# State space layer, filling of the pipeline: the second turn's tokens and projections in the bank of the sums

### Which function is being tuned?

```python
xz = xt @ in_proj
xc, z = (xz[..., :D_INNER], xz[..., D_INNER:])        # 256 and 256 channels
xp = jnp.pad(xc, ((0, 0), (D_CONV - 1, 0), (0, 0)))
xconv = conv_b
for kk in range(D_CONV):
    xconv = xconv + conv_w[:, kk] * xp[:, kk:kk + T, :]
xc = jax.nn.silu(xconv)
dbc = xc @ x_proj
dt = jax.nn.softplus(dbc[..., :DT_RANK] @ dt_w + dt_b)
Bm = dbc[..., DT_RANK:DT_RANK + D_STATE]
Cm = dbc[..., DT_RANK + D_STATE:]
dA = jnp.exp(dt[..., None] * (-jnp.exp(A_log)))
dBx = (dt * xc)[..., None] * Bm[:, :, None, :]
# hnew = dA_t * hprev + dBx_t ; y_t = sum over the states of hnew * C_t, step by step
y = jnp.swapaxes(ys, 0, 1) + Dp * xc
y = y * jax.nn.silu(z)
return y @ out_w + out_b
```

### What does the change do?

The turn 1 now uses `ps_y` in place of `ps_0` for its tokens, its projections, its B and C and its time steps, and the tile `tap` in place of `hT` for its turned tokens. Its tokens are turned in slot (-3, 9) in place of (-2, 7), and the two products of `project_x(1, h)` are made in slots (-2, 3) and (-2, 8) in place of (-1, 0) and (-1, 2); ScalarE and VectorE follow with their own parts. Some waits that only guarded `ps_0` or `hT` no longer hold for turns 0 and 1. All other turns stay in `ps_0`.

```diff
@@ -692,6 +692,12 @@
         def pair(p):
             return 0 <= p < TURNS * V
 
+        def bank(i):
+            return ps_y if i == 1 else ps_0
+
+        def tokens_T(i):
+            return tap[:, :, :].rearrange("p q t -> p (q t)") if i == 1 else hT[:, :]
+
         def nodes(v):
             return v.rearrange("p (q t) -> p q t", q=Q)
 
@@ -887,36 +893,40 @@
             def turn_tokens(i):
                 pe.wait_ge(hin[i % 2], 16 * J * (i // 2 + 1))
                 pe.wait_ge(folded, 2)
-                pe.wait_ge(sz_ready, 2 * i)
+                if i >= 2:
+                    pe.wait_ge(sz_ready, 2 * i)
+                    pe.wait_ge(dt_read, 2 * (i - 1))
                 for g in range(G):
-                    last = pe.transpose(ps_0[:, g * P:(g + 1) * P], ht[:, i % 2, g, :], ident[:, :])
+                    last = pe.transpose(bank(i)[:, g * P:(g + 1) * P], ht[:, i % 2, g, :], ident[:, :])
                 last.then_inc(turned, 1)
 
             def project_x(i, h):
                 pe.wait_ge(hT_ready, i + 1)
                 if h == 0:
-                    pe.wait_ge(dt_read, 2 * i)
-                    pe.wait_ge(dx1_ready, max(0, i - 1))
+                    if i >= 2:
+                        pe.wait_ge(dt_read, 2 * i)
+                        pe.wait_ge(dx1_ready, i - 1)
                 else:
                     pe.wait_ge(xc_ready, 2 * i + 1)
                     pe.wait_ge(y_taken, max(0, 2 * (i - 3) + 1))
-                pe.matmul(ps_0[:, :], w_in[:, h * P:(h + 1) * P], hT[:, :], start=True, stop=True).then_inc(xc_done, 1)
+                pe.matmul(bank(i)[:, :], w_in[:, h * P:(h + 1) * P], tokens_T(i), start=True, stop=True).then_inc(xc_done, 1)
 
             def gate(i, h):
                 pe.wait_ge(xc_ready, 2 * i + 2)
                 pe.wait_ge(y_taken, max(0, 2 * (i - 3) + 2))
                 pe.wait_ge(sz_ready, 2 * i + h)
-                pe.matmul(ps_0[:, :], w_in[:, DI + h * P:DI + (h + 1) * P], hT[:, :], start=True, stop=True
+                pe.matmul(bank(i)[:, :], w_in[:, DI + h * P:DI + (h + 1) * P], tokens_T(i), start=True, stop=True
                           ).then_inc(gate_done, 1)
 
             def project_bc(i):
                 pe.wait_ge(xs_ready, 2 * i + 2)
                 pe.wait_ge(sz_ready, 2 * i + 2)
-                pe.wait_ge(hT_ready, min(i + 2, TURNS))
+                if i >= 1:
+                    pe.wait_ge(hT_ready, min(i + 2, TURNS))
                 pe.wait_ge(z_ready, max(0, i - 2))
                 for g in range(G):
                     for h in range(HV):
-                        last = pe.matmul(ps_0[:, g * 2 * S:(g + 1) * 2 * S], xs[:, i % 3, h, g * P:(g + 1) * P],
+                        last = pe.matmul(bank(i)[:, g * 2 * S:(g + 1) * 2 * S], xs[:, i % 3, h, g * P:(g + 1) * P],
                                          xp[:, h, RK:RK + 2 * S], start=(h == 0), stop=(h == HV - 1))
                 last.then_inc(bc_done, 1)
 
@@ -924,18 +934,21 @@
                 pe.wait_ge(xs_ready, 2 * i + 2)
                 if h == 0:
                     pe.wait_ge(bc_ready, i + 1)
-                    pe.wait_ge(cp_ready, i)
+                    if i >= 2:
+                        pe.wait_ge(cp_ready, i)
                 else:
                     pe.wait_ge(dt_read, 2 * i + 1)
-                    pe.wait_ge(dx0_ready, i)
+                    if i >= 2:
+                        pe.wait_ge(dx0_ready, i)
                 pe.wait_ge(folded, 4)
                 for m in range(HV):
-                    last = pe.matmul(ps_0[:, :], wdt[:, m, h * P:(h + 1) * P], xs[:, i % 3, m, :],
+                    last = pe.matmul(bank(i)[:, :], wdt[:, m, h * P:(h + 1) * P], xs[:, i % 3, m, :],
                                      start=(m == 0), stop=(m == HV - 1))
                 last.then_inc(dt_made, 1)
 
             def split_c(i):
                 pe.wait_ge(bc_ready, min(i + 2, TURNS))
+                pe.wait_ge(hT_ready, min(i + 3, TURNS))
                 pe.wait_ge(z_ready, max(0, i - 1))
                 for j in range(J):
                     for a in range(4):
@@ -1012,6 +1025,7 @@
                 pe.wait_ge(WC_ready, i * G + g + 1)
                 if g == 0:
                     pe.wait_ge(y_read, 2 * i + h)
+                    pe.wait_ge(dt_read, 4)
                 for q in range(S4):
                     for j in range(J):
                         last = pe.matmul(ps_y[j * T:(j + 1) * T, g * P:(g + 1) * P], WC[:, j, g, q, :],
@@ -1031,14 +1045,18 @@
                     sums(w // 2 - 2)
                 if unit(w - 1):
                     flip(w - 1)
-                if u in (0, 2) and turn(k + 2):
+                if u in (0, 2) and turn(k + 2) and k + 2 != 1:
                     project_x(k + 2, u // 2)
+                if k == -2 and u in (3, 8):
+                    project_x(1, u // 8)
                 if u in (1, 3) and turn(k - 1):
                     turn_sums(k - 1, u // 2)
                 if u in (4, 6) and turn(k + 2):
                     gate(k + 2, (u - 4) // 2)
-                if u == 7 and turn(k + 3):
+                if u == 7 and turn(k + 3) and k + 3 != 1:
                     turn_tokens(k + 3)
+                if k == -3 and u == 9:
+                    turn_tokens(1)
                 if u == 8 and turn(k - 1):
                     project_out(k - 1)
                 if u == 10 and turn(k + 2):
@@ -1065,8 +1083,9 @@
 
             def tokens_in(i):
                 act.wait_ge(turned, i + 1)
-                act.wait_ge(gate_done, 2 * i)
-                act.copy(hT[:, :], ps_0[:, :]).then_inc(hT_ready, 1)
+                if i >= 2:
+                    act.wait_ge(gate_done, 2 * i)
+                act.copy(tokens_T(i), bank(i)[:, :]).then_inc(hT_ready, 1)
 
             def x_in(i, h):
                 act.wait_ge(xc_done, 2 * i + h + 1)
@@ -1074,7 +1093,7 @@
                     act.wait_ge(conv_ready, 2 * (i - 1 - EARLY) + h + 1)
                 elif i >= 1:
                     act.wait_ge(conv_first, 2 * (i - 1) + h + 1)
-                act.copy(xcp[:, h, :, K - 1:], ps_0[:, :].rearrange("p (q t) -> p q t", q=Q)).then_inc(xc_ready, 1)
+                act.copy(xcp[:, h, :, K - 1:], bank(i)[:, :].rearrange("p (q t) -> p q t", q=Q)).then_inc(xc_ready, 1)
 
             def silu_x(i, h):
                 if i >= EARLY:
@@ -1089,13 +1108,13 @@
                 act.wait_ge(gate_done, 2 * i + h + 1)
                 if i >= 3:
                     act.wait_ge(y_ready, 2 * (i - 3) + h + 1)
-                act.activation(sz[:, i % 3, h, :], ps_0[:, :], ACT.Silu).then_inc(sz_ready, 1)
+                act.activation(sz[:, i % 3, h, :], bank(i)[:, :], ACT.Silu).then_inc(sz_ready, 1)
 
             def states_of_input(i):
                 act.wait_ge(bc_done, i + 1)
                 if i >= 2:
                     act.wait_ge(DB_ready, (i - 1) * G)
-                v = ps_0[:, 0:G * 2 * S].rearrange("p (g a s) -> p g a s", g=G, a=2)
+                v = bank(i)[:, 0:G * 2 * S].rearrange("p (g a s) -> p g a s", g=G, a=2)
                 step.mark(act.copy(ct[:, i % 2, :, :], v[:, :, 1, :]))
                 act.copy(bt[:, i % 2, :, :], v[:, :, 0, :]).then_inc(bc_ready, 1)
                 step.join()
@@ -1114,8 +1133,8 @@
                     act.wait_ge(dt_ready, n - 1)
                 if i >= 2:
                     act.wait_ge(dx1_done if h else dx0_done, i - 1)
-                step.mark(act.activation(e[:, h, :], ps_0[:, :], ACT.Abs, bias=dtb[:, h:h + 1]))
-                act.activation(dt[:, i % 2, h, :], ps_0[:, :], ACT.Relu, bias=dtb[:, h:h + 1]).then_inc(dt_read, 1)
+                step.mark(act.activation(e[:, h, :], bank(i)[:, :], ACT.Abs, bias=dtb[:, h:h + 1]))
+                act.activation(dt[:, i % 2, h, :], bank(i)[:, :], ACT.Relu, bias=dtb[:, h:h + 1]).then_inc(dt_read, 1)
                 step.join()
                 act.activation(e[:, h, :], e[:, h, :], ACT.Exp, scale=-1.0).then_inc(e_ready, 1)
 
@@ -1168,13 +1187,15 @@
                 if u in (5, 7) and turn(k + 2):
                     silu_z(k + 2, (u - 5) // 2)
                 if u == 8:
-                    if turn(k + 3):
+                    if turn(k + 3) and k + 3 != 1:
                         tokens_in(k + 3)
                     if turn(k + 2):
                         silu_x(k + 2, 0)
                         silu_x(k + 2, 1)
                 if u == 8 and turn(k + 1):
                     logarithms(k + 1)
+                if k == -3 and u == 10:
+                    tokens_in(1)
                 if u == 11 and turn(k + 2):
                     states_of_input(k + 2)
                 if u == 12 and turn(k + 1):
@@ -1187,8 +1208,10 @@
                     states_in(w - 1, 0)
                     if u % 2 == 0:
                         states_in(w - 1, 1)
-                if u in (0, 2) and turn(k + 2):
+                if u in (0, 2) and turn(k + 2) and k + 2 != 1:
                     x_in(k + 2, u // 2)
```

(8 more changed lines are left out.)

### What did one profiled run look like?

How to read it: one execution, slowest core, us unless ns; L and a number is a source line. 1 busy time by engine, 2 the same in 40 slices (tenths; PEclk the granted TensorE clock), 3 DMA queues, 4 the chain that set the end, 5 groups by cost and what they waited for, 6 DMA issues and landing times. The chain is left out here.

```text
span 3871.1 us, 82456 instructions
## 1 busy us (share of the span) xinstructions
PE 3157.2 (82%) x29152; PEld 2179.9 (56%) x29152; DVE 2993.0 (77%) x5896; ACT 2599.1 (67%) x5235; POOL 2375.2 (61%) x2879
## 2 busy tenths in 40 slices
PE   7999579999999999999987777688848866578486
PEld 3776346666666666666665454366636533357355
DVE  3999569999999999999998466389958763178754
ACT  4888389999999999999995210166756463077562
POOL 2899478898998988888884000168755230044850
PEclk7999689999999999999999567777768877789698
DMA  3000100000000000000000512500000013500424
GB/s 93 24 24 26 48 7 13 24 24 23 24 22 20 19 23 24 24 23 24 23 18 21 141 46 93 201 29 23 12 6 1 1 25 122 208 5 1 117 59 125
DMA packets 271006, 172.53 MB, mean 45 GB/s; under 512 B 41648, under 2 KB 249976, under 8 KB 268536
## 3 DMA queue, kind: packets, MB, share of 16 engines
q1 hardware_dynamic: 270600, 167.25, 15.1%
HBM read 116.59 MB, written 50.60 MB: 43 GB/s over the span
## 5 line engine op out<-in xcount | busy, mean ns | idle before, releaser
L1223 DVE TENSOR_TENSOR_SCAN mam_hs<-mam_dA,mam_ps_b 128x1024 f32<-128x1024 f32 x512 | 1141.6, 2271 | 83.7 <-issue 43.8
L1143 ACT ACTIVATE mam_dA<-mam_dt,mam_A 128x496 f32<-128x496 f32 x1024 | 658.7, 710 | 0.4
L1005 PE MATMUL mam_ps_h<-mam_ident,mam_hs 128*128 128x128 f32 x4096 | 548.9, 277 | 64.0 <-ACT mam_hTb L1151 36.0
L1005 PEld LDWEIGHTS mam_ps_h<-mam_ident,mam_hs 128*128 128x128 f32 x4096 | 453.3, 142 | 229.2 <-issue 150.7
L1151 ACT COPY mam_hTb<-mam_ps_h 128x512 f32<-128x512 f32 x768 | 423.7, 588 | 95.9 <-PE mam_ps_h L1005 95.9
L991 PE MATMUL mam_ps_b<-mam_DB,mam_dtxt 32*128 32x512 f32 x2048 | 292.1, 637 | 78.1 <-DVE mam_hs L1223 74.0
L1017 PEld LDWEIGHTS mam_ps_y<-mam_hTb,mam_WC 128*32 128x32 f32 x8192 | 209.0, 110 | 133.1 <-issue 124.3
L1017 PE MATMUL mam_ps_y<-mam_hTb,mam_WC 128*32 128x128 f32 x8192 | 276.7, 276 | 0.3 <-issue 0.3
L774 POOL TENSOR_TENSOR mam_cv<-mam_cv,mam_tap 128x512 f32<-128x512 f32 x180 | 238.9, 1327 | 14.1
L810 POOL TENSOR_TENSOR mam_WC<-mam_cp,mam_m 128x128 f32<-128x128 f32 x512 | 194.3, 410 | 19.9 <-POOL mam_cv L774 14.8
L1233 DVE COPY mam_hTb<-mam_ps_h 128x512 f32<-128x512 f32 x256 | 174.3, 681 | 37.3 <-PE mam_ps_h L1005 35.4
(11 more groups left out here) (721 smaller groups left out, 8280.3 us busy)
## 6 DMA issues: line engine op xcount, KB each, us to landing
moe_wg<-in_L_ffn_weight SPq DMA_DIRECT2D x32, 1024.0 KB, 8.2
rnn_xr<-x SPq DMA_DIRECT2D x23, 512.0 KB, 6.3
l1y_wh<-mode_weights SPq DMA_DIRECT2D x16, 544.0 KB, 3.8
gat_hg<-in_x SPq DMA_DIRECT2D x16, 512.0 KB, 7.2
h<-gat_out SPq DMA_DIRECT2D x32, 256.0 KB, 2.3
mam_ht<-h SPq DMA_DIRECT2D x128, 64.0 KB, 2.0
mam_hr<-h SPq DMA_DIRECT2D x128, 64.0 KB, 2.0
mam_xt<-in_x SPq DMA_DIRECT2D x128, 64.0 KB, 2.1
```

The costliest lines, as they stand in the source:

```text
L1005: last = pe.transpose(ps_h[n][:, q * P:(q + 1) * P], hs[:, w % 3, c:c + P], ident[:, :])
L1143: act.activation(dA[:, h, :, n, 1:], dt[:, i % 2, h, :].rearrange("p (q t) -> p q t", q=Q)[:, :, 1:], ACT.Exp, scale=A[:, h, n:n + 1]).the ...
L1223: dve.tensor_tensor_scan(hs[:, w % 3, :], dA[:, h, first:first + 2, :, :].rearrange("p q s t -> p (q s t)"), ps_b[:, 2 * (w % 2):2 * (w % ...
```

### How long did it take before?

| | |
|---|---|
| time, median of 3 runs | 3880.18 us (3868.65 to 3884.69) |
| the profiled execution: its own time, its span | 3872.9 us, 3871.1 us |
| last instruction of the graph attention on ScalarE | ends at 419.75 us |
| first ScalarE instruction of the state space layer | 442.71 us |
| first scan | 510.46 us |
| TensorE clock granted from 433 to 503 us, five stretches of 14 us | 0.50, 0.50, 0.70, 0.55, 0.60 of full speed |
| TensorE clock granted from 560 to 1760 us | 1.00 |
| busy from 560 to 1160 us (600 us) | DVE 566.39, ACT 551.83, PE 551.28, POOL 536.69 us |

### What was predicted before the run?

Before the first scan VectorE was taken to wait for ScalarE's decays of turn 0, behind one serial chain through a single bank. Gains of 4.95 and 3.1 us, taken as 8, gave 3880 - 8 = 3872 us, range 3862 to 3881.

### Did it help?

The kernel needs nearly the same time, 0.47% less.

| | before | after |
|---|---|---|
| time, median of 7 runs each | 3878.95 us (3868.65 to 3884.69) | 3860.86 us (3848.3 to 3867.25) |
| ratio after / before, 95% interval | | 0.9953 (0.9936 to 0.997) |
| span of the profiled execution | 3871.1 us | 3864.4 us |
| first ScalarE instruction of the state space layer | 442.71 us | 442.81 us |
| first scan | 510.46 us | 495.27 us |

The change makes the kernel faster by 18 us, or by 11.6 to 24.8 us as the interval times 3879 has it. The forecast was 8 us. The first scan starts 15.19 us sooner, not 8.

A forecast was written before the change was run, and what follows sets the result against it.

The forecast's parts named there:

- Step one: Ahead of turn 0's decays: turn 1's two products and copies move up, so the silu(z) table load starts sooner; 4.95 us.
- Steps two and three: Turn 1's two time-step products stop waiting for the copies of C (1.50 us) and of the turned steps (1.71); counted 3.1.
- Added to turn 0's own chain ... should cost about nothing: Ahead of turn 0's gates: one more transposition and two products replace the same transposition later, at about no cost.
- the scans keep the advance: Behind the first scan: later turns, paced by VectorE, keep the 8 us by which the first scan starts earlier.

### Why was the prediction wrong in its size?

The forecast was 8 us, from 3880 to 3872; the kernel became 18 us faster (3878.95 to 3860.86 us, ratio 0.9953, 0.9936 to 0.997). The main cause of what the forecast left out is TensorE's clock: in the kernel before, the products of turn 0 (the first group of sequences) ran at 1.2 GHz; in the kernel after, most of them ran at 2.4 GHz, which took 5.1 us off the way to the first scan in the first profile. Another 1.6 us there are order that the forecast had put at nothing.

- **Step one, that the table load and silu(z) of turn 1 come about 4.95 us sooner because turn 1's two products and copies have left the chain: right.** Counted from the end of turn 0's softplus, ScalarE's decays of turn 0 began after 16.52 us before and after 11.70 in the kernel after, 4.82 less.
- **Steps two and three, that turn 1's time-step products no longer wait for two copies out of the shared bank, counted as 3.1 us: the mechanism right, the size mixed with the clock.** The two places gave 1.71 + 2.13 = 3.84 us. With these two waits alone put back, the first scan came 4.06 us later, but then the second time-step product also took 3.75 us in place of 1.88. And with both waits in place but TensorE kept busy in the kernel before, ScalarE's wait for that product was 0.44 us in place of 2.04. So at the high clock much less hangs on the second wait than at the low one. All three steps together gave 8.68 us for the 8.05 counted: from turn 0's softplus to the first scan it took 35.56 us in both profiles of before and 26.87 to 26.89 in all three of after.
- **"Added to turn 0's own chain ... should cost about nothing": this step failed.** The layer's first 32.2 us, up to the end of turn 0's softplus (ScalarE's work on the time steps, the last part of turn 0's preparation ahead of turn 1's), became 25.58, 27.73 and 27.66 us: a gain of 4.5 to 6.6 us where the forecast had 0. I took every product of turn 0 at the duration that it had in the rows of before, 2.04 to 2.08 us, as if that belonged to the product. In the kernel after it was 1.10 us. The chain's seven products of turn 0 add up to 2.08 + 2.04 + 2.07 + 2.04 + 3.62 + 3.69 + 1.96 = 17.50 us before, and to 1.57 + 1.10 + 1.12 + 1.10 + 1.97 + 3.56 + 1.96 = 12.38 in the first profile of after, 5.12 less. The transposition and copy of turn 1 that no longer stand between the second silu(z) and silu(x) gain 2.35 - 0.49 = 1.86, the later first product (5.26 in place of 4.98 us after the start) loses 0.28. Together 6.70, measured 6.61. In the other two profiles, where the clock rose later, turn 1's first product still ran at 1.2 GHz and held turn 0's first gate up by 0.8 us (a pause of 1.50 us ahead of it in place of 0.69). What the whole change gives with the clock low throughout, no run shows.
- **That the clock, and not the order, makes the larger part is shown by two experiments.** Two executions of one program (turn 1's tokens early and nothing else) gave 25.48 and 31.94 us, one with turn 0's products at 1.10 and one at 2.04 us. Keeping TensorE busy with extra transpositions in the kernel before, its order untouched, took 9.9 us off the way to the first scan. The granted clock says the same: from 7 to 14 us after the layer's start it is 0.50 in both profiles of before, and 1.00, 0.65 and 0.65 in the three of after.
- **Why the change raises it: likely because TensorE works with fewer pauses, not proven.** Before, a pause of about 0.7 us for the copy stands behind each product, and the clock was low for 26 us or more in two profiles of two. In the kernel after, and in its two variants with the waits put back and with the tokens one step later, the clock was up within 12 us in five of five. It rose at two places: behind the early transposition of turn 1's tokens, which fills the pause ahead of turn 0's first product (6 us after the start, three of the six executions with it, one of them without turn 1's products), or where other work of turn 1 fills a later pause. With the early transposition alone it was one of two, and with a single burst of four extra transpositions in its place none of two. So where the rise comes is in part luck of the execution; the change makes an early one likely. The Trainium skill, "TensorE: Matmul & The Clock Gate", part 1, says that the throttled state is the default and that activity releases it; the traces agree, with 0.50 over the first 5 us of the layer in all eleven profiles without a long run of extra transpositions ahead of it, and 0.61 to 0.94 in the three with one.
- **That the scans keep the advance: right, but for 0.8 us.** In each of the three profiles of after the scans of turn 0 gave back 0.8 us, because TensorE was at the low clock again for a few us just behind the first scan (eight state transpositions took 1.97 us in place of 1.09). What the later scans add differs between executions of before by as much as it does between before and after. In the first profiles the last scan started 13.3 us sooner.
- **The time.** The first scan came 13.1 to 15.3 us sooner by the three profiles, 12.3 to 14.5 with the 0.8 given back. The interval of the time, 11.6 to 24.8 us, holds that; what its middle of 18 us has beyond it is not explained. The profiled execution of after gained only 6.7 us in all, since what follows its last scan took 1765 us in place of 1759. Over all fourteen profiles that part took 1754 to 1769 us in the kernels with turn 1's products in their old place and 1758 to 1776 in those with the new one: it scatters by as much as the whole gain, and a small effect of the change there is neither shown nor excluded.

### What carries over to other kernels?

A duration of a TensorE row holds for the clock of that row: before a product's time is put into a sum, read the granted clock of its stretch, and where it is 0.50, work out both cases. In a filling, where one engine hands each product to the next through one bank, a second independent chain in a second bank not only overlaps with the first but can bring the clock up for both. What a removed wait gives depends on the clock too: with the same wait ahead of a product in place, ScalarE waited 2.04 us for it at 1.2 GHz and 0.44 at 2.4. Where no such work is at hand, extra transpositions into an unused bank during the waits can raise the clock: on the kernel before they gave 0.9961 (0.9947 to 0.9976), about what the change gave. On top of the change they gave no more that is clear of the noise (0.9944) until a load that TensorE now waited for was moved ahead; both together gave 0.9917 (0.9901 to 0.9933), against 0.9955 (0.9939 to 0.9971) for the change alone on the same chip.

### What did the runs show of the hardware?

- The clock's rise is not fixed by the program. One program had it 6 us after the layer's start in one execution and some 30 us after it in another; the kernel after had it at 6, 12 and 12 us. The Trainium skill, in the same part of the page on TensorE, says that the chip's watching runs freely and does not begin with the kernel, so that the instant depends on where the work falls. The rows agree in that the instant differs between executions of one program, but the spread here, some 24 us where the work has pauses, is far wider than the half microsecond either way that it tells of, and no run here shows where in the watching the work fell.
- The clock fell again inside the filling: in all three profiles of after the four products of turn 0's first time steps took 3.54 to 3.56 us, and the four of the second, some 5 us later, 1.95 to 1.96.
- The same thing lies ahead of the layer. The first ScalarE instruction of the state space layer came at 442.6 to 444.1 us in eight profiles and at 432.6 to 433.3 in six, and kernels with no edit ahead of it are in both groups. The difference arises between 40 and 80 us in the filling of the graph attention: from 60 to 80 us the granted clock is 0.53 to 0.58 in each of the eight and 1.00 in each of the six. In after's first and third profile, stretches 40 to 60 and 60 to 80 us:

```profile
40.00:60.00 20.00, 14.96 (x61) 8.80 (x61) 2.94 (x12) 4.35 (x9) 3.07 (x3) 0.57 0.00 1
60.00:80.00 20.00, 18.41 (x75) 10.82 (x74) 8.77 (x18) 10.14 (x31) 7.54 (x8) 0.57 0.00 0
```

```profile
40.00:60.00 20.00, 14.58 (x64) 7.85 (x63) 4.30 (x15) 4.62 (x10) 3.07 (x3) 0.66 0.00 1
60.00:80.00 20.00, 18.48 (x163) 12.43 (x164) 13.30 (x28) 17.24 (x51) 13.16 (x13) 1.00 0.00 1
```

In the second TensorE gets through 163 instructions from 60 to 80 us in place of 75, and the layer behind starts 9.5 us sooner. At the end of the two executions 5.9 us of that are left (3864.4 and 3858.5 us), beside the 19 us by which the seven executions of after differ.
